# One gather tile in 64 fetched row by row from two other queues; edge data loaded for 2 and 8 chunks at a time

## The edit

In every round of 16 chunks, the fourth tile of the last chunk is not gathered by GpSimd. SP and ScalarE load its 128 source numbers from `far_src` into registers, 4 or 8 at a time, and issue one transfer of 640 bytes for each row, 80 rows by SP and 48 by ScalarE, into a spare tile `far`; one transfer then copies `far` into its place in `rows`, once the slot is free. That happens 25 times in each layer. `attr` is loaded for 2 chunks in one transfer, `src` and `sph` for 8, into two buffers each. The loops over chunks have bodies of 16 chunks in place of 8. The core of the diff:

```diff
-HEAD = 5 * BODY
+ROUND = 2 * BODY
+HEAD = 3 * ROUND
 BEHIND = 3
+PAIR = 2
+FAR_AT = ROUND - 1
+FAR_COPY = FAR_AT + 3
+FAR_SP = {2: 8, 3: 4, 4: 8, 5: 4, 6: 4, 7: 8, 8: 4, 9: 4, 10: 8, 11: 4, 12: 4, 13: 8, 14: 4, 15: 4, 16: 4}
+FAR_ACT = {2: 4, 3: 8, 5: 4, 6: 8, 7: 4, 8: 8, 10: 4, 11: 8}
...
-    head = min(HEAD, C // BODY * BODY)
-    n_bodies = (C - head) // BODY
+    head = min(HEAD, C // ROUND * ROUND)
+    n_rounds = (C - head) // ROUND
...
-    STORE = (17, 14)
+    STORE = (18, 15)
...
+    n_far = C // ROUND
+    n_pairs, n_groups = -(-C // PAIR), -(-C // BODY)
...
-        attr = sb("attr", [P, RING, CHUNK])
-        src = sb("src", [P, RING, TILES], i32)
-        sph = sb("sph", [P, RING, TILES, SPH])
+        attr = sb("attr", [P, 2, PAIR, CHUNK])
+        src = sb("src", [P, 2, BODY, TILES], i32)
+        sph = sb("sph", [P, 2, BODY, TILES, SPH])
+        far = sb("far", [P, FEAT])
+        far_src = sb("far_src", [1, P], i32)
...
+        def rows_landed(l, c, k):
+
+            slot = ring(l, k)
+            far_before = n_far if l == 1 and slot == ring(0, FAR_AT) else 0
+            each = 16 * TILES // RING
+            start = each * (l * C - slot + RING) - 16 * far_before
+            if slot == ring(l, FAR_AT):
+                each, start = each - 16 // ROUND, start + k * 16 // ROUND - (16 if k == FAR_AT else 0)
+            return c * each + start
...
+        def far_rows(l, c, k, table):
+
+            for off, n in table.items():
+                if (off - k) % ROUND or off > ROUND + FAR_AT or not in_range(c - off, ROUND * n_far):
+                    continue
+                first = sum(m for o, m in table.items() if o < off)
+                return (c - off), first, n
+            return None
...
+        def far_index(engine, first, n):
+
+            return nc.values_load_multi_w_load_instructions(
+                far_src[0:1, first:first + n], engines=[engine], min_val=0, max_val=NT * P - 1,
+                skip_runtime_bounds_check_because="src holds numbers of nodes, all below NT * P")[1]
...
-            def load_edges(l, c, k):
-
-                g, slot = chunk_no(l, c), ring(l, k)
-                at = held(sp, c)
...
+            def attr_load(l, at, n, b, i):
+
+                return (attr[0:(2 - l) * K1[l], b, i:i + n, 0:COLS[l]],
+                        d[f"attr{l}"][bass.ds(at, n), :, :].rearrange("c k e -> k c e"))
+
+            def src_load(at, n, b):
+                return src[:, b, 0:n, :], d["src"][bass.ds(at, n), :, :].rearrange("c p t -> p c t")
+
+            def sph_load(at, n, b):
+                return (sph[:, b, 0:n, :, :].rearrange("p c t m -> p c (t m)"),
+                        d["sph"][bass.ds(at, n), :, :].rearrange("c p e -> p c e"))
+
+            def load_pair(l, c, k):
+
+                n = min(PAIR, C - c) if isinstance(c, int) else PAIR
+                g, b = chunk_no(l, c), pair_buf(l, k)
                 if reached(g, RING):
-                    sp.wait_ge(fc1_done, g - 3)
+                    sp.wait_ge(fc1_done, g - 1 if l == 1 and isinstance(c, int) and c == 0 else g - 2)
                     sp.sem_inc(turn["sp"])
-                loads_of = edge_loads(l, at, slot)
-                sp.dma_start(*loads_of[0]).then_inc(attr_in[slot], 16)
-                if reached(g, RING):
-                    sp.wait_ge(rows_in[slot], slot_loads(g - RING, slot, 16 * TILES))
+                sp.dma_start(*attr_load(l, held(sp, c), n, b, 0)).then_inc(attr_in[b], 16)
+
+            def load_group(l, c, k):
+
+                n = min(BODY, C - c) if isinstance(c, int) else BODY
+                g, b = chunk_no(l, c), group_buf(l, k)
+                if reached(g, ROUND):
+                    early = l == 1 and isinstance(c, int) and c == 0
+                    sp.wait_ge(prod_done, 2 * (n_groups - 2) * BODY if early else 2 * (g - BODY))
                     sp.sem_inc(turn["sp"])
-                sp.dma_start(*loads_of[1]).then_inc(src_in[slot], 16)
-                if reached(g, RING):
-                    sp.wait_ge(hot_ready, g - 3)
+                sp.dma_start(*src_load(held(sp, c), n, b)).then_inc(src_in[b], 16)
+                sp.dma_start(*sph_load(held(sp, c), n, b)).then_inc(sph_in[b], 16)
+
+            def load_far_src(at):
+                sp.dma_start(far_src[0:1, :], d["src"][bass.ds(at, 1), :, TILES - 1],
+                             allow_slow_non_contiguous=True).then_inc(far_src_in, 16)
+
+            def copy_far(l, c):
+
+                at, g = held(sp, c), chunk_no(l, c)
+                sp.wait_ge(far_by_sp[l], sum(FAR_SP.values()) * (c - FAR_AT) + 16 * sum(FAR_SP.values()))
+                sp.sem_inc(turn["sp"])
+                sp.wait_ge(far_by_act[l], sum(FAR_ACT.values()) * (c - FAR_AT) + 16 * sum(FAR_ACT.values()))
+                sp.wait_ge(prod_done, 2 * (g - 3))
+                sp.sem_inc(turn["sp"])
+                sp.dma_start(rows[:, ring(l, FAR_AT), TILES - 1, :], far[:, :]).then_inc(far_copied, 16)
+                last = isinstance(c, int) and c + ROUND >= C
+                if not last or l == 0:
+                    load_far_src(held(sp, c + ROUND) if not last else FAR_AT)
+
+            def fetch_far(l, c, k):
+                mine = far_rows(l, c, k, FAR_SP)
+                if mine is None:
+                    return
+                at, first, n = mine
+                if first == 0:
+                    if not (l == 0 and isinstance(at, int) and at == 0):
+                        sp.wait_ge(far_copied, at + 16 * n_far * l)
+                        sp.sem_inc(turn["sp"])
+                    sp.wait_ge(far_src_in, at + (16 * n_far * l + 16))
                     sp.sem_inc(turn["sp"])
-                sp.dma_start(*loads_of[2]).then_inc(sph_in[slot], 16)
+                for p, v in enumerate(far_index(mybir.EngineType.SP, first, n), first):
+                    sp.dma_start(far[p:p + 1, :], d[f"table{l}"][bass.ds(v, 1), :]).then_inc(far_by_sp[l], 16)
...
                 def step(c, k, tile):
-                    if in_range(c, C) and reached(c, early if l == 0 else RING):
-                        load_edges(l, c, k)
+                    if k % PAIR == 0 and in_range(c, C) and reached(c, 2 * PAIR):
+                        load_pair(l, c, k)
+                    if k % BODY == 0 and in_range(c, C) and reached(c, 2 * BODY):
...
                         store_node(l, tile(STORE[l]))
+                    if (k - FAR_COPY) % ROUND == 0 and in_range(c - FAR_COPY, ROUND * n_far):
+                        copy_far(l, c - FAR_COPY + FAR_AT)
+                    if l == 1 and isinstance(c, int) and c == min(FAR_SP):
+                        sp.wait_ge(tab_stored[0], 16 * (NT - 1))
+                        sp.wait_ge(tab_stored[1], 16)
+                    fetch_far(l, c, k)
                 over_steps(sp, step, base[NT - 1] + STORE[l])
...
+            def gather_tile(l, slot, b, i, t):
                 return nc.gpsimd.indirect_dma_start(
-                    out=rows[:, k, t, :], out_offset=None, in_=d[f"table{l}"][0:NT * P, :],
-                    in_offset=bass.IndirectOffsetOnAxis(ap=src[:, k, t:t + 1], axis=0))
+                    out=rows[:, slot, t, :], out_offset=None, in_=d[f"table{l}"][0:NT * P, :],
+                    in_offset=bass.IndirectOffsetOnAxis(ap=src[:, b, i, t:t + 1], axis=0))
 
             def gather(l, c, k):
-                g, slot = chunk_no(l, c), ring(l, k)
+                g, slot, b = chunk_no(l, c), ring(l, k), group_buf(l, k)
                 if reached(g, RING):
                     pool.wait_ge(prod_done, 2 * (g - 3))
-                pool.wait_ge(src_in[slot], slot_loads(g, slot))
+                pool.wait_ge(src_in[b], group_loads(l, c, k))
                 pool.sem_inc(turn["pool"])
-                for t in range(TILES):
-                    gather_tile(l, slot, t).then_inc(rows_in[slot], 16)
+                for t in range(TILES - 1 if k == FAR_AT else TILES):
+                    gather_tile(l, slot, b, k % BODY, t).then_inc(rows_in[slot], 16)
...
+            def fetch_far(l, c, k):
+                mine = far_rows(l, c, k, FAR_ACT)
+                if mine is None:
+                    return
+                at, first, n = mine
+                if first == 0:
+                    if isinstance(at, int) and at == 0:
+                        if l == 0:
+                            for s in range(RING):
+                                act.wait_ge(table0_stored[s], 16 * len(range(s, n_quads, RING)))
+                        else:
+                            act.wait_ge(tab_stored[0], 16 * (NT - 1))
+                            act.wait_ge(tab_stored[1], 16)
+                    if not (l == 0 and isinstance(at, int) and at == 0):
+                        act.wait_ge(far_copied, at + 16 * n_far * l)
+                        act.sem_inc(turn["act"])
+                    act.wait_ge(far_src_in, at + (16 * n_far * l + 16))
+                    act.sem_inc(turn["act"])
```

(144 more changed lines are left out.)

## The computation

```python
f0, f1 = x0 @ Wl1_0, einsum('num,uv->nvm', x1, Wl1_1)     # one map of every node: the table
e0, e1 = f0[edge_src], f1[edge_src]                       # one row of 160 numbers for each edge
h = silu(edge_scalars @ Wfc1)                             # relu in the second layer
w0, w1, w2, w3 = split(h @ Wfc2)                          # 192 weights for each edge
mid0 = w0 * e0 * sh0
mid1 = w3 * einsum('eum,em->eu', e1, sh1)
mid2 = w1[:, :, None] * e0[:, :, None] * sh1[:, None, :]
mid3 = w2[:, :, None] * e1 * sh0[:, :, None]
n0..n3 = segment_sum(mid0..mid3, edge_dst)                # sums over the edges of each destination
x = layernorm(x + sc + gate * (n0..n3 @ Wl2))             # then the second layer in the same way
```

## Where the time went without the edit

| what | value |
|---|---|
| time, median of 3 runs | 4138.98 us (4138.7 to 4143.3) |
| the profiled execution | 4145.17 us, span 4143.4 us |
| busy: TensorE / its weight loads | 3604.2 us (87%) / 2894.9 us (70%) |
| busy: VectorE | 3414.6 us (82%) |
| busy: GpSimd, 3224 gathers at 950 ns, and idle before them | 3064.4 us, 1029.1 us |
| busy: ScalarE | 670.5 us (16%) |
| VectorE waiting for gathered rows | 439.9 us, 632 times |
| granted clock of TensorE, mean | 0.975 |

### Profiler output for the unedited kernel

How to read it: one execution, slowest core, us unless ns; L and a number is a source line. 1 busy time by engine, 2 the same in 40 slices (tenths; PEclk the granted TensorE clock), 3 DMA queues, 4 the chain that set the end, 5 groups by cost and what they waited for, 6 DMA issues and landing times. The chain is left out here.

```text
span 4143.4 us, 99030 instructions
## 1 busy us (share of the span) xinstructions
PE 3604.2 (87%) x24044; PEld 2894.9 (70%) x24044; DVE 3414.6 (82%) x12542; ACT 670.5 (16%) x1322; POOL 3095.1 (75%) x3248
## 2 busy tenths in 40 slices
PE   7888988898888889989878988888888888888887
PEld 6667766676667667767766767777777776777776
DVE  5788888888888888888867888888888888888887
ACT  1011211111121111112111111111111111111111
POOL 6777777777777777777757777777777777777776
PEclk8999999999999999999989999999999999999999
DMA  5333333333333333333323333333333333333332
GB/s 138 76 83 82 82 82 82 84 82 82 82 82 82 82 83 82 82 81 83 84 58 74 76 75 76 77 75 76 76 76 77 75 76 76 76 76 76 76 75 66
DMA packets 471117, 330.12 MB, mean 80 GB/s; under 512 B 300929, under 2 KB 412992, under 8 KB 471052
## 3 DMA queue, kind: packets, MB, share of 16 engines
q0 software_dynamic: 155280, 264.50, 27.2%
q1 hardware_dynamic: 314412, 63.63, 7.9%
q10 hardware_dynamic: 1360, 1.24, 0.1%
HBM read 312.94 MB, written 16.06 MB: 79 GB/s over the span
## 5 line engine op out<-in xcount | busy, mean ns | idle before, releaser
L490 POOL DMA_INDIRECT rows<-table,src x3224 | 3064.4, 950 | 1029.1 <-issue 872.0
L1150 PE MATMUL bank<-hot,prod 128*128 128x96 f32 x6448 | 1396.3, 298 | 443.5 <-DVE acc L837 434.4
L1150 PEld LDWEIGHTS bank<-hot,prod 128*128 128x128 f32 x6448 | 989.4, 193 | 697.5 <-DVE prod L817 465.2
L1152 PE MATMUL bank<-hot,prod 128*128 128x48 f32 x6448 | 1127.2, 257 | 0.0
L1152 PEld LDWEIGHTS bank<-hot,prod 128*128 128x128 f32 x6448 | 988.5, 194 | 0.0
L564 ACT ACTIVATE hidden<-bank 128x256 f32<-128x256 f32 (+1 forms) x806 | 395.1, 490 | 3138.5 <-PE bank L1115 3122.8
L774 DVE TENSOR_TENSOR sh_vec<-rows,sph 128x384 f32<-128x384 f32 x806 | 449.7, 558 | 448.9 <-DMA rows<-table,src 439.9
L809 DVE TENSOR_TENSOR prod<-bank,rows 128x256 f32<-128x256 f32 x1612 | 674.7, 419 | 105.3 <-PE bank L1132 2.6
L1115 PE MATMUL bank<-attr,fc1w 128*128 128x256 f32 (+1 forms) x1612 | 733.8, 538 | 2.9 <-ACT hidden L564 2.5
L1132 PEld LDWEIGHTS bank<-fc2w,hidden 100*128 100x128 f32 x3224 | 557.3, 193 | 207.2 <-issue 207.2
L1128 PE MATMUL bank<-fc2w,hidden 128*128 128x384 f32 x1612 | 614.3, 506 | 0.0
(11 more groups left out here) (109 smaller groups left out, 1540.0 us busy)
## 6 DMA issues: line engine op xcount, KB each, us to landing
rows<-table,src POOLq DMA_INDIRECT x3224
attr<-in_attr SPq DMA_DIRECT2D x403, 32.0 KB
src<-in_src SPq DMA_DIRECT2D x806, 2.0 KB
sph<-in_sph SPq DMA_DIRECT2D x806, 8.0 KB
attr<-in_attr SPq DMA_DIRECT2D x403, 20.0 KB
x_in_t<-in_xt SPq DMA_DIRECT2D x49, 96.0 KB, 2.7
x_in<-in_x SPq DMA_DIRECT2D x49, 80.0 KB, 2.3
table<-maps SPq DMA_DIRECT2D x49, 80.0 KB, 1.6
```

The source lines that it names most:

```text
L490: return nc.gpsimd.indirect_dma_start(out=rows[:, k, t, :], out_offset=None, in_=d[f"table{l}"][0:NT * P, :], in_offset=bass.IndirectOffse ...
L1150: mm(ps[:, 0:AB_COLS], p[:, 0:C_AT], o[:, 0:SPH, :].rearrange("p b w -> p (b w)"), start=(t == 0), stop=last, skip_group_check=True)
L1152: done = mm(ps[:, AB_COLS:COUNT_COLS], p[:, C_AT:PROD], o[:, 0:SPH + 1:SPH, :], start=False, stop=last, skip_group_check=True)
```

## On the chip

Change in run time: -0.42%.

The changed kernel takes 4123.4 us (median of 6 runs, 4120.3 to 4125.3) against 4139.8 us: a ratio of 0.9958, 95% interval 0.9946 to 0.9971. That is 16 us of the 63 us forecast.

A forecast was written before the change was run, and what follows sets the result against it. The prediction took GpSimd's gather issue to bound the kernel: 50 gathers fewer at 1.255 us take 63 us off, with nothing deducted for the added transfers and loads, giving 4078 us, range 4063 to 4100.

The forecast's parts named there:

- GpSimd sets the pace: Where the change acts, GpSimd is held up only by its own issue; waits between gathers at most 0.3 us.
- By the mean step these are 50 x 1.255 = 63 us, all of it on the path: GpSimd's chain: 25 gathers fewer in each layer, each worth the mean gather step, shorten the kernel by 63 us.
- Both followers have over 10% of slack, so a shorter GpSimd chain is passed on to the end: In the two long stretches TensorE is busy 89% and 86%, VectorE 86% and 81%, so both can follow faster gathers.
- At 0.33 us for one issue: SP's 80 row transfers in each round of sixteen chunks take 26 us of about 80; ScalarE's 48 about 16 us.
- the 1.1 feared: Microseconds SP might need for each row, register reading included, making a round 95 us instead of 80.
- The strongest way to a slower end: Register reads before each row make SP hold back the copy of the spare tile; kernel at about 4900 us.

## Looking back

### Why the prediction was wrong in size

**The main cause.** The 50 gathers fell out as forecast, 62.5 us of GpSimd's chain, and 42 us of it came back as longer gathers: in the two profiled executions the gathers' time over 945 ns went from 19.5 to 61.6 us. A gather that starts while VectorE runs a product with both inputs in SBUF waits until that product ends. With one input of the two such products of a chunk moved to PSUM, and everything else of the change kept, the gathers went back from 964 to 950 ns and the kernel from 4123.4 to 4080.1 us. TensorE's mean granted clock, which fell from 0.975 to 0.952 with the change, was 0.951 in that kernel too, so the lower clock is not what took the 42 us.

**"GpSimd sets the pace" held.** After the change too it waits for no other engine for more than 0.3 us inside a layer.

**"By the mean step these are 50 x 1.255 = 63 us, all of it on the path" was the step that failed.** It took the step of a gather as a constant of GpSimd. It is not: 93 of the 3224 gathers before were already over 1000 ns (277 of 3174 after), and of the time over 946 ns after the change 56 us fell on gathers that began during one of VectorE's two products. The mean of 1.25 us stayed low because VectorE, waiting for rows, ran at a nearly fixed phase against the gathers: it began a chunk 1.7 us after the chunk's last gather in the median, and up to 5.3 us after it in the changed kernel. With one gather of 32 left out and nothing else changed, 82 us were gained where 125 would be due: a chunk with three gathers leaves VectorE 3.75 us for some 4.3 us of work, it starts the next two chunks late, and its products then meet the starts of gathers, at 0.43 us for each short chunk.

**"Both followers have over 10% of slack, so a shorter GpSimd chain is passed on to the end" was wrong in kind.** The slack is real as an average, and VectorE catches up within four or five chunks, from 4.9 us behind the last gather to 1.6 in the second layer. But while it catches up it lengthens the very chain that it follows.

**Nothing was put in for the loop bodies of 16 chunks.** VectorE's body grew from about 265 to 535 instructions, and each jump back then takes 2.77 us in place of 0.23. VectorE's loop of 16 chunks alone, put into the kernel before, made it 34 us slower (4177.0 us), 29 of them longer gathers. In the changed kernel the stall and the short chunk fall together at the end of a round, and their costs do not add: 29 us and 50 x 0.43 = 21 us would be 50, and 42 were measured. With VectorE's loop split into halves of 8 chunks, and so without the stall, at the price of a few more instructions on VectorE, the kernel took 4119.3 us. How the 42 us divide between the two stays open; what both act through is shown.

**"At 0.33 us for one issue" was too low for the row transfers, and that cost nothing.** With the reading of its number a row took SP 0.54 us in the mean of 4000, so 80 rows fill 43 us of a round and not 26; it stayed far from the 1.1 feared, and without all 6400 of them the kernel took 4125.1 us, the same as with them. The strongest way to a slower end, SP as the limit, did not happen.

### What to carry to other kernels

The step of a bottleneck engine may depend on the phase of the engine that follows it. Before pricing work taken off it, look at its longest instances in the trace and at what ran beside them; a maximum of 1.33 us beside a median of 0.95 is such a hint. A change that shortens the chain in one place of a round, or lengthens a loop body, moves that phase; here taking the collision away was worth more than twice what the change itself brought.

### What was not expected of the hardware

A product on VectorE with both inputs in SBUF held up a GpSimd gather that started during it, by up to 0.39 us, to the product's end; a product that began after the gather did not. The same product with one input in PSUM took as long (553 against 558 ns) and held up almost nothing. A backward jump on VectorE cost 2.77 us where the body had 511 to 560 instructions in the trace and 3.17 us where it had 501 to 549, and 0.22 to 0.23 us with 254 to 283. On SP it cost 2.47 us with 349 instructions and 0.25 us with 343.
